# Products for the maxima of two heads on 64 rows each, in the full attention of a two-layer kernel

**Profiler page.** How to read it: one execution, slowest core, us unless ns; L and a number is a source line. 1 busy time by engine, 2 the same in 40 slices (tenths; PEclk the granted TensorE clock), 3 DMA queues, 4 the chain that set the end, 5 groups by cost and what they waited for, 6 DMA issues and landing times. The chain is left out here.

```text
span 2525.2 us, 38276 instructions
## 1 busy us (share of the span) xinstructions
PE 2265.8 (90%) x12822; PEld 1053.2 (42%) x12822; DVE 1549.1 (61%) x3524; ACT 1181.6 (47%) x1893; POOL 365.4 (14%) x457
## 2 busy tenths in 40 slices
PE   5899999957999999953799999999999967999998
PEld 3233333335777777732322222222222214666665
DVE  5877777536333333268888888888888505555555
ACT  3355655613344334310247777777777732222221
POOL 4134334331000000033300000000000011000000
PEclk8799999978999999976679999999999987999999
DMA  5322222120000000000501211211111010000000
GB/s 133 97 46 53 59 48 51 24 72 1 1 0 0 0 0 0 1 0 0 157 2 23 42 23 26 42 23 26 38 26 26 6 59 0 5 4 4 8 4 9
DMA packets 52726, 71.96 MB, mean 28 GB/s; under 512 B 20912, under 2 KB 39296, under 8 KB 48000
## 3 DMA queue, kind: packets, MB, share of 16 engines
q1 hardware_dynamic: 52608, 70.36, 11.6%
HBM read 52.97 MB, written 15.25 MB: 27 GB/s over the span
## 5 line engine op out<-in xcount | busy, mean ns | idle before, releaser
L671 DVE TENSOR_REDUCE att_negmax<-att_one 128x1 f32<-128x1024 f32 x512 | 603.3, 1220 | 126.8 <-PE att_one L498 126.6
L498 PE MATMUL att_st<-in_q,in_k 96*128 96x512 bf16 x1024 | 393.4, 387 | 12.8 <-ACT att_prob L626 4.9
L1478 PEld LDWEIGHTS moe_py<-moe_down,moe_hidden 128*128 128x128 f32 x3200 | 377.7, 192 | 62.6 <-issue 62.6
L498 PE MATMUL att_one<-in_k,in_q 96*128 96x512 bf16 x1024 | 361.9, 399 | 22.6 <-DVE att_negmax L671 14.1
L1478 PE MATMUL moe_py<-moe_down,moe_hidden 128*128 128x128 f32 x3200 | 378.9, 275 | 0.0
L626 ACT ACTIVATE HT<-att_st 128x512 f32<-128x512 f32 x512 | 279.8, 597 | 151.9 <-PE att_st L498 151.9
L626 ACT ACTIVATE att_prob<-att_st 128x512 f32<-128x512 f32 x512 | 278.0, 597 | 93.1 <-PE att_st L498 93.1
L1540 ACT ACTIVATE moe_hidden<-moe_pa,cols 128x512 f32<-128x512 f32 x256 | 176.2, 688 | 251.6 <-PE moe_pa L1468 250.8
L1583 DVE SCALAR_TENSOR_TENSOR moe_acc<-moe_py,moe_gch,moe_acc 128x128 f32<-128x128 f32 x480 | 135.2, 345 | 248.8 <-PE moe_py L1478 247.8
L498 PEld LDWEIGHTS att_st<-in_q,in_k 96*128 96x128 bf16 x1024 | 97.6, 97 | 430.4 <-ACT att_prob L626 191.0
L1468 PE MATMUL moe_pa<-HT,moe_up 128*128 (+1 forms) x576 | 261.7, 597 | 5.6 <-ACTq L1521 4.6
(11 more groups left out here) (243 smaller groups left out, 2243.8 us busy)
## 6 DMA issues: line engine op xcount, KB each, us to landing
in_q<-parts SPq DMA_DIRECT2D x48, 193.5 KB
in_k<-parts SPq DMA_DIRECT2D x48, 193.5 KB
in_q<-parts SPq DMA_DIRECT2D x48, 192.0 KB
in_k<-parts SPq DMA_DIRECT2D x48, 192.0 KB
parts<-OT SPq DMA_DIRECT2D x24, 258.0 KB, 6.6
parts<-OT SPq DMA_DIRECT2D x24, 256.0 KB, 4.5
att_recip<-rsum SPq DMA_DIRECT2D x128, 32.0 KB
X<-in_L_attn_x SPq DMA_DIRECT2D x4, 512.0 KB, 6.1
```

What stands on the lines that cost most here:

```text
L498: last = pe.matmul(dst[:, c:c + n], left[:, j, r * P:(r + 1) * P], right[:, j, t0:t0 + n], start=True, stop=not masks, skip_group_check=True)
L671: dve.tensor_reduce(negmax[buf][:, k:k + 1], one[k % 2][:, 0:width(r)], AX.X, ALU.max, negate=True).then_inc(one_free, 1)
L1478: last = pe.matmul(py[e % NB][:, t, :], hidden[:, e % NB, f, t * P:(t + 1) * P], down[:, e, f, :], start=f == 0, stop=f == FB - 1)
```

**Starting point.**

- median of 3 runs: 2527.27 us (2514.5 to 2528.46)
- profiled execution, time and span: 2526.93 us, 2525.2 us
- TensorE, VectorE, ScalarE busy, 1400 to 1600 us: 194.41, 162.37, 148.05 of 200 us
- TensorE clock granted, 1400 to 2000 us: 1.00
- reduction of 1024 scores, VectorE, L671: 1220 ns mean, 512 times
- exponential of 512 scores, ScalarE, L626: 597 ns mean, 1024 times

**Reference program.**

```python
h = rmsnorm(X, norm1_w)
q = (h @ wq).reshape(B, S, N_HEADS, D_HEAD)      # k, v alike
scores = jnp.einsum('bshd,bthd->bhst', q, k) * scale
attn = jax.nn.softmax(scores, axis=-1)
ctx = jnp.einsum('bhst,bthd->bshd', attn, v).reshape(B, S, d)
X = X + ctx @ wo
```

**Modification.** The products for the maxima get query and key tiles of their own (`AQ`, `AK`), of 64 rows per head: 24 + 24 + 16, so that of the nine products of parts that of the third query part with the third key part is left out there. Two heads lie above each other. A *wave* is two products of 512 keys, one on rows 0 to 63 and one on rows 64 to 127, into the two halves of `one`. VectorE reduces a wave to two half maxima, and one operation joins the halves of a whole unit. The score tiles have two buffers instead of three; the loops of VectorE, ScalarE and GpSimd are written out; the second pass keeps its 64 steps and two halves of `st`. Transpose and waves are put between the steps by a count.

```diff
+        WAVES = [(p, r, half) for p in range(2) for r in range(NT) for half in range(2)]
+        W = len(WAVES)
+        AHEAD = 6
+        STEPS = [(r, j, half) for r in range(NT) for j in range(G) for half in range(2)]
+        NS = len(STEPS)
...
+            def wave(v, k):
+                p, r, half = WAVES[k]
+                if k == 1 and v:
+                    pe.wait_ge(flip_free, v)
+                elif k >= 2 or v:
+                    pe.wait_ge(wave_free, v * W + k - 1)
+                for n in range(2):
+                    rows = slice(64 * n, 64 * n + 64)
+                    last = pe.matmul(one[k % 2][:, n, :], AQ[v % 2][rows, p, r * P:(r + 1) * P],
+                                     AK[v % 2][rows, p, HEADS_AT(half)], start=True, stop=True)
+                last.then_inc(wave_ready, 1)
...
+            def ahead(u, n):
+
+                if n < W - AHEAD:
+                    if u + 1 < NU:
+                        wave(u + 1, n + AHEAD)
+                elif n == W - AHEAD:
+                    if u + 2 < NU:
+                        pe.wait_ge(IN.maxima_in[u % 2], IN.MAXIMA_LOADS * (u // 2 + 2))
+                        wave(u + 2, 0)
+                elif n == W - AHEAD + 1:
+                    if u + 1 < NU:
+                        flip_max(u + 1)
+                elif u + 2 < NU:
+                    wave(u + 2, n - (W - AHEAD) - 1)
...
+                for s, (r, j, half) in enumerate(STEPS):
+                    pe.wait_ge(prob_ready, NS * u + s + 1)
+                    pe.matmul(st[:, s % 2, :], K[u % 2][:, j, r * P:(r + 1) * P], Q[u % 2][:, j, HEADS_AT(half)],
+                              start=True, stop=True).then_inc(st_ready, 1)
+                    while done < (s + 1) * (W + 1) // NS:
+                        ahead(u, done)
+                        done += 1
+                    if j % 2 == 1 and half == 1 and (r or u):
+                        before, key_tile = (u, r - 1) if r else (u - 1, NT - 1)
+                        if j == 1:
+                            pe.wait_ge(prob_ready, NS * before + 2 * G * (key_tile + 1) + 2)
+                            if r == 1:
+                                pe.wait_ge(o_kept, 2 * u + 2)
+                        values(before, key_tile, j // 2)
...
+            def maximum(v, k):
+                p, r, half = WAVES[k]
+                dve.wait_ge(wave_ready, v * W + k + 1)
+                dve.tensor_reduce(piecemax[v % 2][:, half, p:G:2, r], one[k % 2][:], AX.X,
+                                  ALU.max, negate=True).then_inc(wave_free, 1)
+
+            def join_pieces(v):
+                dve.wait_ge(wave_free, (v + 1) * W)
+                both = piecemax[v % 2][:].rearrange("p n j r -> p n (j r)")
+                dve.tensor_tensor(negmax[v % 2][:, 0:32], both[:, 0], both[:, 1], ALU.min).then_inc(joined, 1)
```

More of the change, by code:

```diff
@@ L32 @@
 RMS_EPS = 1e-06
-FULL = [[(0, 0, HALF, ()), (HALF, HALF, HALF, ())] for _ in range(NT)]
 class Chain:
@@ L291 @@
 class AttentionInputs:
-    NBUF = 3
-    QK_LOADS = 16 * (2 * PARTS + 1)
+    MAXIMA_LOADS = 16 * 2 * 2 * PARTS
     STORES = 16 * 2 * PARTS
@@ L300, in __init__ @@
         sem = lambda n: new_semaphore(nc, M, f"{name}_{n}")
-        n = self.NBUF
         self.banded = layer == 0
+        self.NBUF = n = 3 if self.banded else 2
+        self.QK_LOADS = 16 * (2 * PARTS + self.banded)
         self.block = BLOCK if self.banded else P
@@ L309, in __init__ @@
         self.K = [sb(f"k{i}", tile, BF16) for i in range(n)]
+        if not self.banded:
+            self.AQ = [sb(f"aq{i}", [P, G // 2, T], BF16) for i in range(n)]
+            self.AK = [sb(f"ak{i}", [P, G // 2, T], BF16) for i in range(n)]
+            self.maxima_in = [sem(f"maxima_in{i}") for i in range(n)]
         self.v9 = sb("v9", [P, B, UPB, NT, G, HD + 1])
@@ L341, in store, with wait_stored @@
                              self.staged(b, n)[:, i].rearrange("p t c -> p (t c)")).then_inc(self.parts_out[b], 16)
-    def load(self, sp, v, s):
+    def wait_stored(self, sp, v):
         if v % UPB == 0:
@@ L347, in load, with load_maxima @@
                 sp.wait_ge(self.parts_out[b], self.STORES)
+    def load_maxima(self, sp, v, s):
+        self.wait_stored(sp, v)
+        b, g = divmod(v, UPB)
+        flat = lambda t, a, n: t[a:a + n].rearrange("r p t -> r (p t)")
+        for pair in range(2):
+            for i in range(PARTS):
+                reps = PARTS if i < PARTS - 1 else PARTS - 1
+                at = 64 * pair + PARTS * HD * i
+                heads = self.parts[:, b, g, :, :, 2 * pair:2 * pair + 2, :].rearrange("n d i h t -> n d i (h t)")
+                query = heads[0, :, i].unsqueeze(1).broadcast_to([HD, reps, 2 * T])
+                sp.dma_start(flat(self.AQ[s], at, HD * reps), query).then_inc(self.maxima_in[s], 16)
+                sp.dma_start(flat(self.AK[s], at, HD * reps), heads[1, :, 0:reps]).then_inc(self.maxima_in[s], 16)
+    def load(self, sp, v, s):
+        self.wait_stored(sp, v)
         columns = G * NT * self.block
@@ L355, in load @@
             sp.dma_start(flat(self.K[s], rows.start, rows.stop), self.kparts[v]).then_inc(self.qk_in[s], 16)
+        if not self.banded:
+            return
         maxima = flat(self.Q[s], KROWS, KROWS + PARTS).rearrange("r (h c) -> r h c", c=2 * self.block)
@@ L439, in _, with attend_full @@
             sp.wait_ge(IN.parts_out[0], IN.STORES)
-            IN.load(sp, 0, 0)
+            if IN.banded:
+                IN.load(sp, 0, 0)
+            else:
+                IN.load_maxima(sp, 0, 0)
             sp.wait_ge(third, 4)
             IN.store(sp, 1)
-def attend(nc, M, name, segments, IN):
+def attend_full(nc, M, name, IN):
     with ExitStack() as ctx:
@@ L457, in attend @@
         sb = lambda n, shape, dt=F32: ctx.enter_context(nc.sbuf_tensor(f"{name}_{n}", shape, dt))
-        NBUF, QK_LOADS = IN.NBUF, IN.QK_LOADS
-        Q, K, v9, qk_in = IN.Q, IN.K, IN.v9, IN.qk_in
-        negmax = [sb(f"negmax{i}", [P, P]) for i in range(NBUF)]
+        Q, K, AQ, AK, v9 = IN.Q, IN.K, IN.AQ, IN.AK, IN.v9
+        piecemax = [sb(f"piecemax{i}", [P, 2, G, NT]) for i in range(2)]
+        negmax = [sb(f"negmax{i}", [P, P]) for i in range(2)]
         mparts = sb("mparts", [32, PARTS, P], BF16)
@@ L465, in attend @@
         sums, recip = sb("sums", [P, 32]), sb("recip", [P, T])
-        one = [ctx.enter_context(nc.psum_tensor(f"{name}_one{i}", [P, T], F32)) for i in range(2)]
+        one = [ctx.enter_context(nc.psum_tensor(f"{name}_one{i}", [P, 2, HALF], F32)) for i in range(2)]
         st = ctx.enter_context(nc.psum_tensor(f"{name}_st", [P, 2, HALF], F32))
         o = ctx.enter_context(nc.psum_tensor(f"{name}_o", [P, T], F32))
-        clean = sem("clean")
-        one_ready, one_free = sem("one_ready"), sem("one_free")
+        clean, wave_ready, wave_free = sem("clean"), sem("wave_ready"), sem("wave_free")
@@ L471, in attend @@
+        joined, flip_ready, flip_free = sem("joined"), sem("flip_ready"), sem("flip_free")
         max_split, max_in, split_chain = sem("max_split"), sem("max_in"), sem("split_chain")
         st_ready, prob_ready, prob_free = sem("st_ready"), sem("prob_ready"), sem("prob_free")
-        o_kept, o_done, sums_in, inverted = sem("o_kept"), sem("o_done"), sem("sums_in"), sem("inverted")
-        o_half = sem("o_half")
+        o_half, o_kept, o_done = sem("o_half"), sem("o_kept"), sem("o_done")
+        sums_in, inverted = sem("sums_in"), sem("inverted")
@@ L475, in attend @@
         rsum_out, recip_in, recip_clean = sem("rsum_out"), sem("recip_in"), sem("recip_clean")
         block = ctx.enter_context(nc.Block())
[L478 to L593, removed]
@@ L595, in _ @@
+        WAVES = [(p, r, half) for p in range(2) for r in range(NT) for half in range(2)]
[3 more added lines that the diff above has]
+        NS = len(STEPS)
+        HEADS_AT = lambda half: slice(half * HALF, (half + 1) * HALF)
         @block.tensor
         def _(pe):
-            pe.wait_ge(qk_in[0], QK_LOADS)
-            pe.wait_ge(clean, NBUF)
-            for k in range(ITEMS):
-                stage1(pe, 0, k, k, k % 2)
@@ L601, in _ @@
-            flip_max(pe, 0, ITEMS, 0)
-            pe.wait_ge(qk_in[1], QK_LOADS)
-            for k in range(AHEAD):
-                stage1(pe, 1, k, ONE + k, k % 2)
-            pe.wait_ge(clean, NBUF + 1)
-            pe_unit(pe, 0, 0)
-            for u in range(1, NU):
-                pe_unit(pe, (u - 1) // NBUF, (u - 1) % NBUF + 1)
-            pe.wait_ge(prob_ready, STEPS * NU + 2)
-            for part in range(2):
-                values(pe, NU - 1, NT - 1, part)
+            def wave(v, k):
[9 more added lines that the diff above has]
+                last.then_inc(wave_ready, 1)
@@ new lines, in flip_max @@
+            def flip_max(v):
+                pe.wait_ge(joined, v + 1)
+                pe.transpose(one[1][:, 0, 0:P], negmax[v % 2][:], M["identF"][:]).then_inc(flip_ready, 1)
+            def ahead(u, n):
```

(173 more changed lines are left out.)

**Effect.** Change in run time: +1.4%.

The kernel takes 2560.91 us in the median of four runs (2559.15 to 2561.99), against 2527.86 us before: ratio 1.0137, 95% interval 1.011 to 1.0165, so 33 us slower.

What follows compares the result with a forecast made beforehand. The prediction took a loop through ScalarE as the bound: per unit 3.0 us for first-half waves, plus 0.8 for second-half waves, less 0.8 for the transpose, net 3.0; over 15 units 45 us, thus 2572 us, range 2535 to 2612.

Steps and rivals of the forecast that it cites:

- The loop, not TensorE's 97% busy time, sets the period.: Attention groups of four steps: a loop through ScalarE closes the 2.87 us period, so halving the maxima products frees only waiting slots.
- ScalarE's idle gap there: Last unit, without maxima products: exponentials begin 2.92 us apart, with the same idle gap claimed as in the other groups.
- A wave in front of the value products costs 0.32 to 0.42 us in eight of sixteen groups, 3.0 us a unit.: First half of a unit: a wave between fourth score product and value products adds 0.32 to 0.42 us, about 3.0 per unit.
- In the second half of a unit a wave delays the second step by about 0.1 us.: Second half of a unit: the wave delays the second step by about 0.1 us, 0.8 us in all.
- The transpose may give back 0.8 us.: Transpose of the maxima in a unit: better covered in the new order, it may give back 0.8 us.

**Why the prediction was right in direction and too high by 11 us.**

The main cause of the 33 us: the period of this stage is closed by a loop, score product, exponential on ScalarE, next score product into the same half buffer, value products, next score product (a group is one turn of it: four steps, each a score product and its exponential, and eight value products); and the change put the waves, pairs of products with a change of tile shape on both sides, onto that loop. With the same pairs moved to where TensorE waits for an exponential anyway (0.47 and 0.53 us before the third score product in the last unit after the change, which has no waves), the kernel took 2516.29 us instead of 2560.91.

- *The loop, not TensorE's 97% busy time, sets the period.* Right. In the kernel before with half of the maxima products left out and nothing added, the plain group stayed at 2.86 us against 2.87, and the kernel took 2510.97 us; an issue-bound TensorE would have given 2424. The 16 us that this saved came from two groups that are not plain, one waiting for VectorE and one with the transpose. The last unit, which has no maxima products, had told this already: its groups took 2.87 and 2.92 us, none of them less than a plain group. The prediction read ScalarE's idle gap there as the same; its two rows show 0.48 and 0.76 us against 0.70.
- *A wave in front of the value products costs 0.32 to 0.42 us in eight of sixteen groups, 3.0 us a unit.* Right, near the lower end: the groups measured 3.22 us against 2.87, 0.35 each, 2.8 us a unit. The two figures were the author's estimate, and no run shows the 0.1 us by which they differ: the wave itself costs 0.32 us, as the value products start 0.64 us after the last score product instead of 0.32. The rest of the 0.35 is 0.06 us in every other group, where the first exponential starts 0.49 us after its score product instead of 0.43. That delay also comes in the last unit, without waves; its cause is open. That products on 96 rows cost time there too was shown in the kernel before with its order of issue alone changed: 3.29 us per group with two of them there, 0.42 more than 2.87, and 2595.65 us in its one run.
- *In the second half of a unit a wave delays the second step by about 0.1 us.* The author's estimate, and too small: these groups measured 3.06 us, 0.19 more than 2.87, and so 1.3 us a unit. They take 3.02 and 3.08 us by turns. In the shorter ones the delay of the second step accounts for all of it, at a larger size: the second exponential starts 0.64 us after the first instead of 0.49, and the fourth score product comes 0.65 us after that exponential, as before the change. The wave after the third step costs nothing there, because the fourth score product waits for that exponential anyway. In the longer ones the second exponential comes 0.09 us late, the wave after the third step, which the prediction left out, holds the fourth step up by another 0.06, and 0.06 us is the open delay of the first exponential.
- *Not foreseen:* the last group of a unit holds three waves, the third in front of the value products: 3.34 us, 0.47 more than 2.87.
- *The transpose may give back 0.8 us.* Right for the transpose: its group took 3.65 us before, 0.78 more than 2.87, and the new order has no such wait. But two other groups of the kernel before were long too, one waiting for ScalarE's copy of the results (3.03 us) and one for VectorE (4.09 us), and those waits also vanished inside the new groups. The prediction put them at nothing; they gave back another 1.4 us, so 2.2 us a unit in all.

In sum: 2.8 + 1.3 + 0.5 - 2.2 = 2.4 us a unit, 36 us over 15 units, less 2 us in front; forecast were 3.0 and 45. The costs were forecast 0.8 us a unit too low and the credit 1.4 too low. That the two errors are of opposite sign, and the total comes within 11 us, is luck.

How much is the shape and how much the place was measured too. With one product of 128 rows in the place of each pair, same places, the kernel took 2528.41 us: 32 us of loss belong to the changes of shape. In that run the place still cost 0.22 us in the groups with a wave in front of the value products (3.08 and 3.14 us by turns against 2.87), about what the vanished long groups gave back, so that it comes out level with the kernel before. The timelines show the change of shape by itself: after the change, score product to wave, wave to score product, and either to value products start 0.32 us apart, against 0.22 us between products on 96 rows before it.

The pairs did what they were made for: two of them, four products of 512 keys, end 0.61 us after the first begins, where one product alone spans 0.39 us, so the second pair adds one product's 0.22 us. They brought little, as the time saved lay beside the loop: with the waves moved to harmless places the kernel took 2516.29 us, 10 us less than the kernel before (2526.53 us measured beside it), and that came from the long groups, not from the plain ones.

**What to carry to other kernels.**

Before making work cheaper on the engine that looks full, find a stretch of the same trace in which that work is absent and see whether the period is shorter there; here it was not. When instructions are interleaved on an engine that issues them in program order, as TensorE does in every timeline here, put them where it waits for another engine anyway, and never between the last step of a loop and the work that the next turn waits for: two products of 0.22 us moved there cost 0.42 us a group. Pairs on 64 rows among products on 96 rows paid 0.10 us on each side here, and none between two pairs in a row, so put such products side by side rather than scatter them.

**What the runs showed of the hardware.**

At a granted clock of 1.00 the starts of neighbouring products of 512 columns lay 0.32 us apart where one was on 96 rows and the other a pair on 64 (1719.97, 1720.29, 1720.62 after the change), against 0.22 us between products on 96 rows (1754.09, 1754.31 before it). The first value products, nine columns and f32, also came 0.32 us after a wave (1703.06 to 1703.38) and after a score product (1718.67 to 1718.99), the latter as before the change. Two pairs in a row ended 0.61 us after the first began, 0.22 more than a product alone: no 0.10 us between them. Products on 96 and on 128 rows followed each other at 0.22 us (1750.90, 1751.12 with one product in the place of each pair). Not explained: in many stretches every other group is 0.06 us longer (3.19 and 3.25 us after the change, 2.87 and 2.92 with the waves moved), because its first exponential starts 0.49 instead of 0.43 us after the score product. It takes no pair for that: the run with one product in the place of each pair shows it, and so does the last unit of the kernel before, while its plain groups with maxima products stay at 2.87 us.
